# mLSTM decays from maxima spread by DMA, weights laid out by quad, and layer sums spread over block steps, in a one-core decoder layer

### What is the reference?

```python
x = _layernorm(x + attn(x))        # windowed attention, 16 heads, window 128, projections 256 -> 1024 -> 256
x = _layernorm(x + mlstm(x, ctx))  # 4 heads of 64, sequences of 128 tokens
x = _layernorm(x + moe(x))         # 8 experts, top 2, 256 -> 2 x 256 -> 256
# inside mlstm, per sequence and head:
log_f = jax.nn.log_sigmoid(fg)
pcs = jnp.pad(jnp.cumsum(log_f, axis=-1), ((0, 0), (0, 0), (1, 0)))
mat = pcs[..., :, None] - pcs[..., None, :]
log_D = jnp.where(ltr, mat[..., 1:, 1:], -jnp.inf) + ig[..., None, :]
max_log_D = jnp.max(log_D, axis=-1, keepdims=True)
D = jnp.exp(log_D - max_log_D)
C = (qk / sqrt(dh)) * D
Cn = C / (jnp.maximum(jnp.abs(C.sum(axis=-1, keepdims=True)), jnp.exp(-max_log_D)) + eps)
h = Cn @ v
```

### What does the change do?

- **Weights.** The attention weights in SBUF lie quad by quad, so that the space of a quad is free for expert weights when the last group has done with that quad. The experts' weights are raised and lowered at earlier slots (2 to 7 at slots 113 to 129 instead of 124 to 130), and all but one come through one buffer.
- **Decays.** The logs of the decays were summed by five matmuls for each sequence (a mask by the identity, and four that spread the negated running maxima over the partitions), and ScalarE took the exponential from PSUM. Now the running maxima go to DRAM once a group, a DMA on SyncE's queue spreads those of a sequence over 128 partitions (256 KB) into the tile of the decays, ScalarE takes the exponential in place, and GpSimd zeroes the masked half. PE doesn't wait for the decays before keys times queries. The split of the maxima into two parts on VectorE goes.
- **Blocks and sums.** Steps start at slot 130, at 1.4 a slot. A group's sum is cut in five pieces, one a step: add the second pair rows, add y2, statistics, scales on GpSimd, norm on ScalarE. The first sum starts three steps later, there are three tiles for the running sum instead of two, and the rows of y2 are loaded ahead of the pair rows.
- **Lists.** A group's pairs are listed in slots 10 and 11 of its phase (were 10 and 12), and part 0's lists get a place of their own, so that they load before the last attention outputs.

```diff
 
-EXPERT_SLOTS = ((0, 66), (1, 82), (2, 124), (3, 125), (4, 127), (5, 128), (6, 129), (7, 130))
-FIRST_STEP_SLOT = 131
+EXPERT_SLOTS = ((0, 66), (1, 82), (2, 113), (3, 117), (4, 120), (5, 124), (6, 126), (7, 129))
+FIRST_STEP_SLOT = 130
+NAME_SLOTS = ((0, SLOTS - 2), (1, ALL_SLOTS - 1))
 LIST_SLOTS = ((0, SLOTS), (1, ALL_SLOTS - 1))
-LIST_STEP = 51
+LIST_STEP = 49
+FIRST_SUM = FIRST_BLOCK[1] + 5
+SUM_STEPS = [FIRST_SUM + 3 * g for g in range(PARTS[0][1])]
+SUM_STEPS += [NB + 2 + 3 * k for k in range(GROUPS - PARTS[0][1])]
+ALL_STEPS = SUM_STEPS[-1] + 5
 
 
...
     if n < FIRST_STEP_SLOT:
         return range(0)
-    first = (n - FIRST_STEP_SLOT) * 8 // 5
-    return range(first, NB + 2 if n == ALL_SLOTS - 1 else (n + 1 - FIRST_STEP_SLOT) * 8 // 5)
-
-
-def combined_after(i):
-
-    first = FIRST_BLOCK[1] + 2
-    if i == NB + 1:
-        return range(PARTS[1][0], GROUPS)
-    g, r = divmod(i - first, 3)
-    return range(g, g + 1) if r == 0 and 0 <= g < PARTS[0][1] else range(0)
+    first = (n - FIRST_STEP_SLOT) * 7 // 5
+    return range(first, ALL_STEPS if n == ALL_SLOTS - 1 else (n + 1 - FIRST_STEP_SLOT) * 7 // 5)
+
+
+def sums_at(i, piece):
+
+    return [g for g in range(GROUPS) if SUM_STEPS[g] + piece == i]
 
 
...
         wx = sb("wx", [P, E * 2 * WX], F32R)
         at = 4 * WX
-        w_hi = grid(wx, at, KC, 3 * INNER)
-        w_lo = grid(wx, at + KC * 3 * INNER, KC, 3 * INNER)
+        w_hi = [grid(wx, at + (2 * q) * KC * 3 * QF, KC, 3 * QF) for q in range(QUADS)]
+        w_lo = [grid(wx, at + (2 * q + 1) * KC * 3 * QF, KC, 3 * QF) for q in range(QUADS)]
         at += 2 * KC * 3 * INNER
         xT_hi = grid(wx, at, KC, GT)
         xT_lo = grid(wx, at + KC * GT, KC, GT)
         at += 2 * KC * GT
-        wo_hi = grid(wx, at, INNER // P, DM)
-        wo_lo = grid(wx, at + INNER * DM // P, INNER // P, DM)
+        wo_hi = [grid(wx, at + (2 * q) * OC * DM, OC, DM) for q in range(QUADS)]
+        wo_lo = [grid(wx, at + (2 * q + 1) * OC * DM, OC, DM) for q in range(QUADS)]
 
         big = sb("big", [P, 8704])
...
-        raws = [raw0, big[:, 0:WX], big[:, 5632:5632 + WX]]
-        RAW_OF = (0, 0, 0, 1, 0, 1, 0, 2)
+        raws = [raw0, big[:, 512:512 + WX]]
+        RAW_OF = (0, 0, 0, 0, 0, 0, 1, 0)
...
 
-        sums = [[grid(early, (3 * k + c) * GS * DM, GS, DM) for c in range(3)] for k in range(2)]
-        NR = len(sums)
+        NR = 2
+        NY = 3
+        first_sums = [grid(early, k * GS * DM, GS, DM) for k in range(NY)]
+        other_sums = [[grid(early, (NY + 2 * k + c) * GS * DM, GS, DM) for c in range(2)] for k in range(NR)]
+
+        def sums(g):
+            return first_sums[g % NY], *other_sums[g % NR]
 
         acc = [bank(f"acc{i}") for i in range(2)]
...
+            def store_maxima(j):
+                sp.wait_ge(S["scan_step"], 2 * (j + 1))
+                sp.dma_start(maxima[j:j + 1, :].rearrange("a (k t) -> (a k) t", k=PAIRS), m_rows[:])\
+                    .then_inc(S["m_stored"], 16)
+
+            def spread_maxima(j, s):
+
+                n = j * GS + s
+                if s == 0:
+                    sp.wait_ge(S["m_stored"], 16 * (j + 1))
+                if n:
+                    sp.wait_ge(S["cmat_ready"], 2 * n)
+                else:
+                    sp.wait_ge(S["later_w_ready"], 9)
+                    sp.wait_ge(S["wo_ready"], QUADS)
+                sp.dma_start(decay.rearrange("p h t -> p (h t)"),
+                             maxima[j:j + 1, s * MH * P:(s + 1) * MH * P].to_broadcast([P, MH * P]))\
+                    .then_inc(S["m_loaded"], 16)
+
             def load_expert(e):
...
+                if not last:
                     sp.wait_ge(S["xT_done"], g + 1)
                     sp.dma_start(x_in, rows_of(x, g + 1)).then_inc(S["x_loaded"], 16)
                 if g == 0:
                     load_setup()
-                if g:
+                else:
                     load_context_rows(g - 1)
+                    if g >= 2:
+                        spread_maxima(g - 2, GS - 1)
+                    if last:
+                        load_expert(3)
                     load_context(g - 1)
                     sp.wait_ge(S["yc_done"], GS * g)
                     sp.dma_start(x_res[:], rows_of(x, g)).then_inc(S["xres_loaded"], 16)
-                if g == 1:
-                    load_biases()
-                if g >= 2:
-                    store_y2(g - 2)
-                if g == 2:
-                    sp.wait_ge(S["bias_step"], 6)
-                    load_expert(0)
-                if g == 4:
-                    load_expert(1)
-                if g == 5:
-                    load_expert(2)
-            load_expert(3)
-            load_expert(4)
-            load_expert(5)
+                    if g == 1:
+                        load_biases()
+                    if last:
+                        load_expert(4)
+                    if g >= 2:
+                        store_y2(g - 2)
+                    if g == 2:
+                        sp.wait_ge(S["bias_step"], 6)
+                        load_expert(0)
+                    if g == 4:
+                        load_expert(1)
+                    if g == 5:
+                        load_expert(2)
+                    store_maxima(g - 1)
+                    if last:
+                        load_expert(5)
+                        load_expert(6)
+                    spread_maxima(g - 1, 0)
+                    if last:
+                        load_expert(7)
+                    spread_maxima(g - 1, 1)
+                    spread_maxima(g - 1, 2)
             load_context_rows(GROUPS - 1)
-            load_expert(6)
-            load_expert(7)
+            spread_maxima(GROUPS - 2, GS - 1)
             load_context(GROUPS - 1)
             store_y2(GROUPS - 2)
+            store_maxima(GROUPS - 1)
+            for s in range(GS):
+                spread_maxima(GROUPS - 1, s)
             store_y2(GROUPS - 1)
 
-            def load_sums(g):
-                part = part_of_group(g)
+            def load_y2(g):
                 if g >= NR:
-                    sp.wait_ge(y_stored[g % NR], 16 * (g // NR))
+                    sp.wait_ge(S["sum_step"], 2 * (g - NR + 1))
                 elif g == 0:
                     sp.wait_ge(S["place_i_ready"], GROUPS)
+                    sp.wait_ge(S["blocks_named"], 4)
                     sp.wait_ge(S["y2_stored"], 16 * GROUPS)
+                sp.dma_start(sums(g)[2], y2_view(g)).then_inc(r_loaded[g % NR], 16)
+
+            def load_pairs(g):
+                part = part_of_group(g)
+                if g >= NY:
+                    sp.wait_ge(y_stored[g % NY], 16 * (g // NY))
                 if g == PARTS[part][0]:
                     for k in range(NV):
                         sp.wait_ge(out_stored[k], out_stores(k, FIRST_BLOCK[part] + PBLOCKS[part]))
                 for c in range(2):
-                    sp.dma_start(sums[g % NR][c], pair_out[c * TOKENS + g * GT:c * TOKENS + (g + 1) * GT, :]
+                    sp.dma_start(sums(g)[c], pair_out[c * TOKENS + g * GT:c * TOKENS + (g + 1) * GT, :]
                                  .rearrange("(s p) d -> p s d", p=P)).then_inc(r_loaded[g % NR], 16)
-                sp.dma_start(sums[g % NR][2], y2_view(g))\
-                    .then_inc(r_loaded[g % NR], 16)
-
-            for g in range(NR):
-                load_sums(g)
+
+            def store(g):
+                sp.wait_ge(S["y_done"], GS * (g + 1))
+                sp.dma_start(rows_of(out, g), sums(g)[0]).then_inc(y_stored[g % NY], 16)
+
             for g in range(GROUPS):
-                sp.wait_ge(S["y_done"], GS * (g + 1))
-                sp.dma_start(rows_of(out, g), sums[g % NR][0]).then_inc(y_stored[g % NR], 16)
-                if g + NR < GROUPS:
-                    load_sums(g + NR)
-            for k in range(NR):
-                sp.wait_ge(y_stored[k], 16 * len(range(k, GROUPS, NR)))
-
+                load_y2(g)
+                if g < PARTS[1][0]:
+                    load_pairs(g)
+                if g >= NR:
+                    store(g - NR)
+            for g in range(PARTS[1][0], GROUPS):
+                load_pairs(g)
+            for g in range(GROUPS - NR, GROUPS):
+                store(g)
+            for k in range(NY):
+                sp.wait_ge(y_stored[k], 16 * len(range(k, GROUPS, NY)))
         @block.gpsimd
         def _(pool):
...
                 pool.wait_ge(S["row_ready"], 1)
                 pool.tensor_scalar(head_scale, head_scale, 1.0, None, ALU.add).then_inc(S["row_ready"], 1)
+
+            def mask_decays(j, s):
+
+                pool.wait_ge(S["decay_ready"], MH * (j * GS + s + 1))
+                pool.affine_select(out=decay, in_=decay, compare_op=ALU.is_ge, fill=0.0, base=0,
+                                   pattern=[[0, MH], [1, P]], channel_multiplier=-1).then_inc(S["decay_masked"], 1)
 
             def heads(j, s):
                 n = j * GS + s
...
                 lo, hi = PARTS[p]
```

(135 more changed lines are left out.)

56 lines of the change are left out of this document (16 added, 40 removed).

### What did one profiled run look like?

How to read it: one execution, slowest core, us unless ns; L and a number is a source line. 1 busy time by engine, 2 the same in 40 slices (tenths; PEclk the granted TensorE clock), 3 DMA queues, 4 the chain that set the end, 5 groups by cost and what they waited for, 6 DMA issues and landing times.

```text
span 1253.9 us, 24266 instructions
## 1 busy us (share of the span) xinstructions
PE 1056.1 (84%) x7480; PEld 849.9 (68%) x7480; DVE 841.9 (67%) x3296; ACT 653.4 (52%) x2251; POOL 476.8 (38%) x606
## 2 busy tenths in 40 slices
PE   5999999999999999999999998438888787855570
PEld 4788777778778778777777776335667675744460
DVE  6676567678678768767867868735667475545652
ACT  2666665666676665666675666414444333323331
POOL 6200003404503513521521532765468656534441
PEclk9999999999999999999999998759998898877885
DMA  5001000111110110120110011211122222264515
GB/s 184 12 18 35 20 18 18 35 60 18 36 34 8 32 58 19 31 64 18 19 51 2 18 52 52 95 46 60 55 56 59 73 68 45 78 208 137 161 47 159
DMA packets 69412, 70.75 MB, mean 56 GB/s; under 512 B 23132, under 2 KB 62081, under 8 KB 69290
## 3 DMA queue, kind: packets, MB, share of 16 engines
q1 hardware_dynamic: 59594, 48.60, 13.3%
q0 software_dynamic: 9696, 20.61, 5.7%
HBM read 50.23 MB, written 18.95 MB: 55 GB/s over the span
## 4 chain that ended last, share of the span: by engine, by line
PE 58%; DVE 12%; POOL 11%; ACT 8%; issue 6%; DMA 4%; SPq 0%; DVEq 0%; ACTq 0%; POOLq 0%
PE proj_bank L1566 13%; PE acc L1815 6%; PE proj_bank L1578 6%; PE acc L1618 5%; PE score_bank L1592 4%; PE prob_bank L1630 4%; PE prob_bank L1602 4%; PE log_bank L1668 2%; ACT big L792 2%; PE proj_bank L1840 2%; POOL pair_out L708 1%; POOL big L703 1%; PE prob_bank L1840 1%; PE acc L1811 1%; PE small_bank L1737 1%
## 5 line engine op out<-in xcount | busy, mean ns | idle before, releaser
L1566 PE MATMUL proj_bank<-wx 128*128 128x512 f32 x768 | 213.9, 414 | 12.9 <-ACT big L778 9.5
L792 ACT ACTIVATE big<-big,neg_max 128x128 f32<-128x128 f32 x512 | 198.3, 391 | 15.4 <-DVE neg_max L1056 15.2
L1566 PEld LDWEIGHTS proj_bank<-wx 128*128 128x128 f32 x768 | 135.8, 190 | 52.7 <-ACT big L778 12.5
L771 ACT ACTIVATE big<-proj_bank 128x512 f32<-128x512 f32 x128 | 76.4, 597 | 153.2 <-PE proj_bank L1566 153.2
L669 POOL DMA_INDIRECT pair_table<-pair,place_i x64 | 63.3, 990 | 218.9 <-DVE place_i L1297 202.1
L1076 DVE COPY big<-prob_bank 128x512 f32<-128x512 f32 x128 | 88.0, 687 | 76.2 <-PE prob_bank L1602 75.9
L708 POOL DMA_INDIRECT pair_out<-big,output_of x78 | 80.0, 1026 | 121.1 <-ACT big L939 114.0
L921 ACT ACTIVATE eT_hi<-score_bank 128x256 fp32r<-128x256 f32 x78 | 29.9, 383 | 174.6 <-PE score_bank L1804 173.2
L1052 DVE CUSTOM_DVE_ANT_0 big<-score_bank,mask 128x128 f32<-128x128 f32 x512 | 117.7, 284 | 3.2 <-issue 2.9
L1578 PE MATMUL proj_bank<-wx 128*128 128x256 f32 x726 | 114.0, 293 | 2.8 <-ACT big L771 2.8
L1578 PEld LDWEIGHTS proj_bank<-wx 128*128 128x128 f32 x726 | 94.7, 191 | 10.5 <-ACT big L771 3.6
(11 more groups left out here) (287 smaller groups left out, 2434.7 us busy)
## 6 DMA issues: line engine op xcount, KB each, us to landing
early<-pair_out SPq DMA_DIRECT2D x16, 512.0 KB, 5.7
big<-in_x_dram SPq DMA_DIRECT2D x8, 512.0 KB, 3.9
x_res<-in_x_dram SPq DMA_DIRECT2D x8, 512.0 KB, 4.0
x_res<-in_ctx_dram SPq DMA_DIRECT2D x8, 512.0 KB, 6.5
early<-in_ctx_dram SPq DMA_DIRECT2D x32, 128.0 KB, 2.9
y_rows<-early SPq DMA_DIRECT2D x8, 512.0 KB, 3.1
early<-y_rows SPq DMA_DIRECT2D x8, 512.0 KB, 8.1
out_dram<-early SPq DMA_DIRECT2D x8, 512.0 KB, 3.0
```

The lines of the kernel that those rows point to most:

```text
L792: act.activation(probs[:, k, h, :], probs[:, k, h, :], ACT.Exp, bias=neg_max[:, k, h:h + 1], scale=ATT_SCALE, accum_out=row_sum[:, k, h:h ...
L1566: last = pe.matmul(proj_bank[:], w[:, c, col:col + P], xT_[:, c, :], start=(k == 0), stop=(k == 3 * KC - 1))
```

### What were the times without the change?

| | before |
|---|---|
| median of three runs | 1256.03 us |
| the profiled execution, time | 1255.63 us |
| its span | 1253.9 us |
| PE (TensorE matmul) busy | 1056.1 us, 84% |
| DVE (VectorE) busy | 841.9 us, 67% |
| ACT (ScalarE) busy | 653.4 us, 52% |
| POOL (GpSimd) busy | 476.8 us, 38% |
| chain that ended last | PE 58%, DVE 12%, POOL 11%, ACT 8%, issue 6%, DMA 4% |
| mean granted clock of TensorE, share of full | 0.931 |

### Faster or slower?

Faster: a run takes 2.6% less time than it did.

The changed kernel takes 1223.91 us (median of four, 1222.78 to 1229.21) against 1256.18 us before (median of four, the three runs listed before the change and one more): ratio 0.974, 95% interval 0.9698 to 0.9782. It is faster by 32 us; 66 were forecast. The execution profiled after took 1229.21 us, the longest of the four, so its trace holds some 5 us more than the median has.

What follows compares the result with a forecast made beforehand. The prediction took TensorE to bound the attention stretch (busy 487 of 500 us at full clock). Its terms summed as 1256 - 20 - 13 - 35 - 5 + 7 = 1190 us, range 1168 to 1222.

Steps and rivals of the forecast that it cites:

- The matmuls for the logs of the decays: Attention: five matmuls a sequence, 1.04 us each sequence, about 26 sequences; up to 27 us go, 20 us counted.
- The rival named in the prediction: Attention: ScalarE waits for late spread maxima, 3 us for each of 26 sequences, 78 us; about 1261 us; slower 0.05.
- Expert weights raised inside attention: Most weight work moves into attention slots, where GpSimd has room (161 us of 500 busy); no cost in the sum.
- Between attention and block 0: Between attention and expert blocks: weight work moves into attention and lists come earlier, 13 us gained.
- the last group's mLSTM: Between expert steps: its chain now holds a DMA and a mask, 7 us taken back.
- The sums: Sums' stretch: six sums each hold the steps 9.2 us, 55 in all; cut in pieces, 35 us gained.
- The tail: Behind the last block: loading y2 ahead and a third tile give some 5 us.

### Why the prediction had the direction and missed the size

The change made the kernel 32 us faster (1256.2 to 1223.9 us; ratio 0.974, interval 0.9698 to 0.9782); forecast were 66 us, 1190 in a range of 1168 to 1222. The main cause of what was gained is the closing sum of each group of sequences (rows added, statistics, scales on GpSimd, norm on ScalarE), which now is spread over five steps of the expert blocks: with the whole change in place but all five pieces of a sum in one step, the kernel took 1252.1 us (ratio to before 0.9934), so spreading the pieces is worth 24 of the 32 us (16 to 33 by the ends of the two intervals). The rest of the change brings about 8 us net, where 31 were forecast. Term by term:

- **The matmuls for the logs of the decays, forecast 20 us: the step that failed.** The prediction took their busy time for time on the path: TensorE was busy 487 of 500 us, these matmuls 1.04 us a sequence, and 26 sequences lie in attention. The kernel before with those matmuls left out ran only 4.8 us faster (ratio 0.9962, 0.9943 to 0.9981), and its attention ended 2.8 us earlier. At the place looked at, 0.91 us of matmuls went, 0.41 us of waiting for VectorE came, and 0.34 us were gained; over 17 slots with four sequences, all at the full granted clock, it was 0.3 us a sequence, which for 26 would be 8 us (an estimate). The matmuls had filled waits for ScalarE and VectorE. Some of those 8 us may have gone to the clock: the run without them had half the clock for 10.3 us in attention, where the run before had the full one, which costs 5 us at the most (an estimate: half of 10.3). The Trainium skill, "Perfetto Trace Analysis", section "Identifying the Most-Contended Engine", says that TensorE's matmul busy share is no good measure of how close a kernel is to its roofline, because pipelined instructions look smaller in the trace. No run here measures the distance to a roofline; what they measure is one group's worth, 0.3 us for 1.04 us of busy time.
- **The new path of the decays in the whole: nothing clear of the noise.** The path is: maxima to DRAM, spread by DMA, exponential in place, mask on GpSimd. With logs by matmuls put back and all else as changed, the ratio was 0.9745, against 0.974. The mask does wait on GpSimd behind other work (exponentials done at 310.9 us, mask begun at 315.9, behind the attention scales), but moving mask and head norms ahead of the lists of pairs gave 0.9711 (0.9658 to 0.9764), not clear of 0.974. That what the matmuls were worth and what the new waits cost cancel is argued from these waits, not shown. The rival named in the prediction, 78 us of waits for late DMAs, didn't come: in attention ScalarE waited for the spread maxima twice, 5.4 us in all, the longest 4.8 us with a 512 KB load issued right behind the spread.
- **Expert weights raised inside attention: put at nothing.** The prediction gave this work to GpSimd's free time. From slot 112 to the end of attention it took 96.1 to 97.0 us in the five traces with the new decays and 94.5 us with the matmul decays put back, against 92.3 before. So about 2 us stand beside the moved weights and another 2 beside the new decays; no run has the weights alone put back.
- **Between attention and block 0, forecast 13 us.** The profiled execution has 7.8, six traces have 4.4 to 9.6. GpSimd's work there went from 40.0 to 27.5 us, but TensorE still waited 8.9 us for the first fetched rows (9.8 before). In the run with the old pace of steps, the same program up to slot 130, block 0 came at 831.8 us, against 838.9 before: attention and this stretch together give 7 us, where 33 were forecast.
- **The pace of the expert steps: left out of the sum.** The prediction gave the last group's mLSTM 7 us for its DMA and mask; blocks 0 to 57 took 12.8 us more. The mechanism was in the main wrong: with the matmul decays back, blocks 0 to 27 still took 141.4 us (130.4 before). With only the old pace back, 1.6 steps a slot from slot 131 instead of 1.4 from slot 130, they took 135.3 us and the kernel 1215.7 us (ratio 0.9658, 0.9616 to 0.970), about 10 us better, though the intervals just touch. A slot took 8.0 us with 1.6 steps and 7.3 to 7.5 with 1.4 (estimates: the stretch over its slots): an eighth fewer steps shorten it by less than that, and more steps are left for later.
- **The sums, forecast 35 us: the mechanism right, the size partly by luck.** The stretch of the first six groups' sums (blocks 57 to 77) lost 38.3 us. The pieces are 30.7 of them, by one execution each: with all in one step it took 111.6 us, with them spread 80.9. Three steps took 17.9 us with a sum in them and take 13.0, which is 4.9 us less and 29 us for six sums, where the prediction had each sum hold the steps for 9.2 us and took VectorE's work off that unpriced; ScalarE's wait for GpSimd's scales went from 49.6 to 8.7 us. The other 7.6 us weren't forecast here: before, VectorE stood 7.7 us at the first sum for the load of y2, and with y2 loaded ahead and the first sum three steps later that wait is gone. So the pieces alone fell some 4 us short of the 35, and a wait that the sum left out made it up. Part of the gain goes with TensorE's clock: in this stretch 0.79 of full was granted before, when TensorE stood still six times for VectorE (43.0 us, the longest 13.7) and the clock fell to 1.2 GHz around each sum, and 0.98 after. How much of the 30.7 us that is, no run shows. The Trainium skill, "TensorE: Matmul & The Clock Gate", section "HAM oscillation — how this bites in real kernels", describes a kernel whose waits, there for DMA, throttle TensorE again in every round of its loop. The trace before agrees, with one fall of the clock for each of the six sums.
- **The tail, forecast 5 us: nothing.** From block 77 to the end it is 36.2 us in both. Only the load of y2 came earlier; the four loads of pair rows (512 KB each) now go out together, and the first sum still waits 11.9 us for them (11.4 before, for y2). The wait for y2 that did go was the one at the first group's sum.

### What carries over to other kernels?

A busy share of 97% on TensorE says that little of it was idle, not that each microsecond of it is on the path: before an instruction group is priced by its busy time, look at what the next instruction behind it waits for, or leave the group out once and time it. Here that would have said 5 us instead of 20. Work that makes a round trip over several in-order engines is worth cutting into pieces one step apart, even if no work is saved. And when a schedule carries steps between slots that hold other work, slowing its pace is a cost to be put into the sum.

### What did the hardware show beyond that?

Two executions of the same attention program ended it 8.9 us apart: at 796.1 us, and at 787.2 us in the run that differs only from slot 130 on (a third, with all pieces of a sum in one step, at 793.4). The granted clock fell to half (1.2 GHz) three times between 190 and 430 us in the first, for 13.6 us in all, and in the second not at all from 13.1 to 753.8 us. Half of 13.6 us, 6.8, is the most that this costs (an estimate). In the first, one 256 KB spread with a 512 KB load 0.36 us behind it was in place only 11.4 us after its issue (400.51 to 411.95 us, where ScalarE had waited 4.82 us). Behind that wait TensorE stood still for 2.61 us, and its clock fell at 414.7 us:

```profile
400.51 0.32 SPq L488 DMA_DIRECT2D early<-maxima  x1
400.87 1.13 SPq L526 DMA_DIRECT2D big<-in_x_dram  x1
```

```profile
411.95 1.28 ACT L880 ACTIVATE early<-early,a_tok 128x128 f32<-128x128 f32 x4 [4.82 <-DMA early<-maxima]
```

```profile
413.85 0.95 PE L1638 MATMUL proj_bank<-wx 128*128 128x256 f32 x6 [2.61 <-ACT big L823]
```

The run with the mask first in GpSimd's order has every landing in its trace. There the spreads with the 512 KB load right behind them landed 3.9 to 5.8 us after their issue, in six groups, and 22 of the other 26 after 3.0 to 3.4 us. All 32, and then the one of the same group as above:

```profile
DMA to landing us min/median/max: 3.0/3.2/5.9
```

```profile
early<-maxima SPq DMA_DIRECT2D x1, 256.0 KB, 5.1
```
